# Expert stage of an AdaLN block: GpSimd's program unrolled, index copies dropped, token row and routing weights gathered together

## The chip, the cores and the metric

The kernel runs on one core of a Trainium2 chip. The metric is device time in microseconds (us) for one execution; lower is better. A core has five engines with their own instruction streams, which meet only at semaphores: TensorE (PE; its weight loads are listed as PEld), VectorE (DVE), ScalarE (ACT), GpSimd (POOL) and SyncE (SP). A name with a q (PEq, POOLq) is that engine's sequencer.

## The reference, cut to what matters

The input is 2 sequences of 2048 tokens with 512 features. The block computes, in float32:

```python
h = layernorm(x) * (1 + ca) + sa
x = x + ga * attention(h)                        # 16 heads, 4 key/value groups, ALiBi on sqrt(distance)
h = layernorm(x) * (1 + cb) + sb                 # "h2" in the kernel
scores = h @ gate_w.T + gate_b + bias            # 8 experts
top_scores, top_idx = top_k(scores, 2)
comb = one_hot(top_idx) weighted by softmax(top_scores)      # [token, expert]
hid = silu(einsum('td,ehd->teh', h, w1) + b1)    # 352 hidden features per expert
y = einsum('teh,edh->ted', hid, w2) + b2
x = x + gb * einsum('ted,te->td', y, comb)
```

`sa, ca, ga, sb, cb, gb` are rows of a modulation computed from a small vector per sequence.

## The kernel before, in words

Five stages run one after the other, separated by barriers: modulation, projections, attention, `mix_and_gate` (output projection, residual, second layer norm, gate scores), `route`, and `run_experts`. The change is in the last stage and in how the two before it leave their data.

`mix_and_gate` writes the residual x1 into `out` and the normed h2 into `h2_dram` (L1004, on ScalarE's queue, one write per tile of 128 tokens). `h2_dram` has 4096 rows of 512 float32. The norm on VectorE waits for such a write to land before it reuses the tile (L942, L943).

`route` counts tokens per expert, gives every (token, expert) pair a slot, pads each expert's slots to a multiple of 128, and so makes 72 slot tiles (`ST`), each with one expert. It leaves in SBUF `slot_token` (which token a slot reads), `slot_row` (which row of `out` it adds to) and `tile_expert` (the expert of a tile). The routing weights of a token, 16 float32 (2 sequences x 8 experts, zero where not chosen), go to their own `weight_dram` (L1114, SyncE).

`run_experts` takes the 72 tiles in order. For tile k:

- GpSimd `gather` (L1506 to L1518), called 4 tiles ahead (`RX` is 4): it waits for TensorE's transposes of tile k-4, copies the 128 token numbers into `where` (L1510), waits for the copy, then issues two indirect DMAs: the token rows of h2 into `xt` (L1513), and their 16 weights into `weight` (L1516).
- TensorE transposes the tile into `tx` (L1362), ScalarE copies that to `xtt` (L1418).
- TensorE `up`: reads the expert's number into a register (L1367), waits, multiplies by w1 into `pz` (L1371). VectorE adds b1 (L1464), ScalarE takes tanh (L1431), VectorE makes silu's product `hz` (L1469).
- TensorE `turn` transposes `hz` (L1380), ScalarE copies it to `hzt` (L1424), TensorE `down` reads the number again and multiplies by w2 into `py` (L1389).
- VectorE makes `yb` (L1476), multiplies it by the token's weight for either sequence and by gb (L1482, twice), waits until the scatter of tile k-2 has landed (L1488, `ys` has 2 buffers) and adds the two parts into `ys` (L1490).
- GpSimd `add` (L1520 to L1530): copies the row numbers into `goal` (L1522), waits for the copy, for `ys`, and for the landing of the scatter before it (L1526), and issues an indirect DMA that adds `ys` to rows of `out` (L1528).

A token occurs in two tiles, so two scatters can touch the same row, and each waits for the one before it. One loop turn holds `BODY` = 8 tiles: TensorE's order in it is `turn(k)`, `transposes(k+2)`, `up(k+1)`, `down(k)` (L1393 to L1400); VectorE's `hidden(k+1)`, `output(k)`; GpSimd's `gather(k+4)`, `add(k)`. `apart` (L38) is a semaphore increment on the engine itself, set between a wait and an instruction.

Of the kernel before, what the change touches and what calls it, by code (L numbers as in the profile page):

```python
# [34 lines left out]
ROWS = ST * P  # L35


def apart(engine, sem):  # L38


    engine.sem_inc(sem, 1)  # L41
# [748 lines left out]
def mix_and_gate(nc, x, o_dram, wo_t, gate_w_t, gate_b, gate_bias, ident, rows_bc, top_v, top_i, out, h2_dram,  # L790
# [6 lines left out]
    with ExitStack() as ctx:  # L797
# [39 lines left out]
        with nc.Block() as block:  # L837
# [150 lines left out]
            @block.scalar  # L988
            def _(act):
                act.sem_inc(ht_done, RT)  # L990
                for landed in x1_out + h_out:
                    act.sem_inc(landed, 16)

                def transposed(n, l):
                    k = n * BODY + l
                    act.wait_ge(tp_done, RH + k + 1)

                    act.wait_ge(gate_done, k + 1)
                    nc.scalar.activation(ht[:, l % RT, :, :], tp[l % RT][:], ACT.Copy).then_inc(ht_done, 1)

                    act.wait_ge(x1_done, RP + k + 1)
                    act.dma_start(out[bass.ds(k * P, P), :], xt[:, l % RX, :]).then_inc(x1_out[l % RX], 16)
                    act.wait_ge(h_done, k + 1)
                    act.dma_start(h2_dram[bass.ds(k * P, P), :], hn[:, l % RH, :]).then_inc(h_out[l % RH], 16)  # L1004

                def body(n, more):
                    for u in range(2):
                        for j in range(SUP):
                            transposed(n, u * SUP + j)
                            if j == 0 and (u == 0 or more):  # L1010
                                ln.root(nc, act, n * 2 + u + 1)
# [11 lines left out]
def route(nc, top_v, top_i, before, experts, tile_start, slot_number, row_step, positions, ident, tile_expert,  # L1023
          slot_token, slot_row, weight_dram, fetch):
# [11 lines left out]
    with ExitStack() as ctx:  # L1036
# [64 lines left out]
        with nc.Block() as block:  # L1101

            @block.sync
            def _(sp):
# [9 lines left out]
                sp.dma_start(weight_dram.rearrange("(t p) n -> p t n", p=P),  # L1114
# [174 lines left out]
def run_experts(nc, ident, w1, w2, b1, b2, weights_in, tile_expert, slot_token, slot_row, rows_bc, h2_dram,  # L1289
                weight_dram, out):  # L1290


    RX, RY, RW = 4, 2, 8
    BODY = 8
    LAST = ST // BODY - 1
    PADH = len(HC) * P
    with ExitStack() as ctx:
        m = Mem(nc, ctx)
        idn = m.sb("e_idn", [P, P])
        xt = m.sb("e_xt", [P, RX, DM])  # L1300
# [5 lines left out]
        where = m.sb("e_where", [P, RW], U32)  # L1306
        goal = m.sb("e_goal", [P, RX], U32)
        weight = m.sb("e_weight", [P, RW, B * E])
# [21 lines left out]
        where_done = m.sem("e_where_done")  # L1330
        goal_done = m.sem("e_goal_done")
        weight_in = [m.sem(f"weight_in{k}") for k in range(RW)]
# [7 lines left out]
        with nc.Block() as block:  # L1340
# [7 lines left out]
            def _(pe):  # L1348
                pe.sem_inc(tx_done, RX)  # L1349
# [4 lines left out]
                for s in weights_in:  # L1354
                    pe.wait_ge(*s)

# [8 lines left out]
                def up(n, l):  # L1365
                    k = n * BODY + l
                    e = nc.tensor.value_load(tile_expert[0:1, bass.ds(k, 1)], min_val=0, max_val=E - 1)  # L1367
# [15 lines left out]
                def down(n, l):  # L1383
                    k = n * BODY + l
                    e = nc.tensor.value_load(tile_expert[0:1, bass.ds(k, 1)], min_val=0, max_val=E - 1)
# [7 lines left out]
                def body(n, more):  # L1393
                    for l in range(BODY):
                        turn(n, l)
                        if l < BODY - 2 or more:
                            transposes(*ahead(n, l, 2))
                        if l < BODY - 1 or more:
                            up(*ahead(n, l, 1))
                        down(n, l)  # L1400

                transposes(0, 0)
                transposes(0, 1)
                up(0, 0)
# [5 lines left out]
            def _(act):  # L1410
# [3 lines left out]
                def input_copy(n, l):  # L1414
                    k = n * BODY + l
                    act.wait_ge(tx_done, RX + k + 1)
# [32 lines left out]
            def _(dve):  # L1449
# [22 lines left out]
                def output(n, l, first):  # L1472
# [6 lines left out]
                    dve.wait_ge(weight_in[l], (n + 1) * 16)  # L1479
                    dve.wait_ge(bias_done, 2 + k + 1)  # L1480
                    for b in range(B):
                        nc.vector.scalar_tensor_tensor(out=part[:, b, :], in0=yb[:],  # L1482
                                                       scalar=weight[:, l, bass.ds(e + b * E, 1)],
# [21 lines left out]
            def _(pool):  # L1505
                def gather(n, l):  # L1506
                    k = n * BODY + l
                    pool.wait_ge(tx_done, k + 1)
                    apart(pool, m.passed)
                    nc.gpsimd.tensor_copy(where[:, l:l + 1], slot_token[:, bass.ds(k, 1)]).then_inc(where_done, 1)  # L1510
                    pool.wait_ge(where_done, k + 1)
                    apart(pool, m.passed)
                    pool.indirect_dma_start(xt[:, l % RX, :], None, h2_dram,  # L1513
                                            bass.IndirectOffsetOnAxis(ap=where[:, l:l + 1], axis=0),
                                            bounds_check=NT * P - 1, oob_is_err=False).then_inc(x_in[l % RX], 16)
                    pool.indirect_dma_start(weight[:, l, :], None, weight_dram,  # L1516
                                            bass.IndirectOffsetOnAxis(ap=where[:, l:l + 1], axis=0),
                                            bounds_check=NT * P - 1, oob_is_err=False).then_inc(weight_in[l], 16)  # L1518
# [12 lines left out]

                def body(n, more, first):
                    for l in range(BODY):
                        if l < BODY - RX or more:
                            gather(*ahead(n, l, RX))
                        add(n, l, first)

                for l in range(RX):
                    gather(0, l)
                body(0, True, True)  # L1540
                with pool.Fori(1, LAST) as n:
                    body(n, True, False)
                body(LAST, False, False)


def build(nc, x, wq_t, wk_t, wv_t, wo_t, gate_w_t, gate_b, gate_bias, w1_t, b1, w2_t, b2, c_t, wmod,
# [8 lines left out]
    h2_dram = scratch("h2_dram", (NT * P, DM))  # L1555
    weight_dram = scratch("weight_dram", (NT * P, B * E))

    with ExitStack() as ctx:
# [33 lines left out]
        with ExitStack() as inner:  # L1592
# [20 lines left out]
            with nc.Block() as block:  # L1613

                @block.vector
                def _(dve):
# [6 lines left out]
                  tile_expert, slot_token, slot_row, weight_dram, fetch_down)  # L1623

            run_experts(nc, ident, w1, w2, b1_bc, b2_bc, weights_in, tile_expert, slot_token, slot_row, rows_bc,
                        h2_dram, weight_dram, out)
# [44 lines left out]
```

## Time and profile before

| | us |
|---|---|
| median of 3 runs (2202.53 to 2206.88) | 2206.84 |
| the profiled execution | 2202.01 |
| its span | 2200.2 |
| mean granted TensorE clock, of full speed | 0.951 |
| PE busy / DVE / ACT / POOL | 1936.1 / 1518.8 / 1219.8 / 412.5 |
| first expert instruction on GpSimd, in the span | 1694.25 |
| start of the last scatter | 2192.13 |

The span is the time from the first to the last instruction on record. Busy time is given for each engine, and engines run beside each other, so the column doesn't add up to the span. "Idle before <- X" names what an instruction's engine waited for; "issue" is time in which it waited for nothing that the profile shows. The landing time of a DMA is counted from the start of the instruction that issues it. A matmul's row covers several passes merged (xN).

### The profile page before, as it was taken

What the parts mean: (1) busy time and instruction counts of PE and PEld (TensorE: products, weight loads), DVE (VectorE), ACT (ScalarE), POOL (GpSimd) and SP (SyncE); (2) the same over time, 40 slices, a digit from 0 to 9 for tenths busy, and PEclk for the clock granted to TensorE, in tenths of its full rate; (3) what the DMA queues carried; (4) which work ended last, traced back from release to release, by engine and by line L of the source; (5) the groups of instructions that cost most, each with busy time, mean ns of one, the idle gap of its engine ahead of it and who ended that gap; (6) DMA issues with size and microseconds to landing.
All of it is one profiled execution on the core that took longest, in us unless ns stands there. A gap on an engine that the chain in (4) does not pass through costs nothing. (4 is left out here: it accounts for less than half of the span.)

```text
span 2200.2 us, 49942 instructions
## 1 busy us (share of the span) xinstructions
PE 1936.1 (88%) x17520; PEld 1372.8 (62%) x17521; DVE 1518.8 (69%) x3313; ACT 1219.8 (55%) x2287; POOL 412.5 (19%) x556
## 2 busy tenths in 40 slices
PE   2999599999999999999999999779954999999996
PEld 0555378777777787877877778635542555555553
DVE  3554288888888888887888888657756555555554
ACT  1222288888888888888888888601115222222221
POOL 0000000000000000000000000000001566666664
PEclk7999699999999999999999999989955999999998
DMA  7453412111121211111212111066663344444454
GB/s 259 153 162 115 126 38 53 46 48 47 28 69 28 66 28 47 48 47 28 66 28 67 43 32 28 11 199 223 226 223 84 65 83 78 80 79 83 78 80 61
DMA packets 121529, 184.58 MB, mean 84 GB/s; under 512 B 20620, under 2 KB 72972, under 8 KB 118552
## 3 DMA queue, kind: packets, MB, share of 16 engines
q1 hardware_dynamic: 78072, 97.48, 15.9%
q0 software_dynamic: 22528, 46.75, 11.5%
q10 hardware_dynamic: 20736, 37.76, 4.8%
q8 instruction: 124, 2.03, 0.4%
q14 instruction: 69, 0.57, 0.1%
HBM read 116.63 MB, written 65.30 MB: 83 GB/s over the span
## 5 line engine op out<-in xcount | busy, mean ns | idle before, releaser
L669 ACT ACTIVATE a_xs<-a_xs,a_mn 128x1664 f32<-128x1664 f32 (+15 forms) x512 | 614.5, 1202 | 97.6 <-DVE a_mn L620 96.1
L746 PE MATMUL a_t<-a_idn,a_xs 128*128 128x128 f32 x4352 | 632.5, 277 | 14.5 <-ACT a_rt L691 9.9
L620 DVE CUSTOM_DVE_ANT_0 a_xs<-a_s,a_dist 128x1024 f32<-128x1024 f32 (+7 forms) x512 | 503.4, 987 | 188.8 <-PE a_s L721 185.9
L746 PEld LDWEIGHTS a_t<-a_idn,a_xs 128*128 128x128 f32 x4352 | 496.7, 141 | 126.7 <-issue 32.3
L721 PE MATMUL a_s<-a_kp,a_qp 128*128 128x512 f32 (+3 forms) x1280 | 448.4, 416 | 52.2 <-DVE a_mn L620 33.1
L685 ACT ACTIVATE a_pt<-a_t 128x512 f32<-128x512 f32 x704 | 398.3, 589 | 79.8 <-PE a_t L746 79.1
L630 DVE COPY a_pt<-a_t 128x512 f32<-128x512 f32 x384 | 264.0, 687 | 43.1 <-PE a_t L746 42.8
L758 PE MATMUL a_o<-a_pt,v_all 128*32 128x128 f32 x8704 | 290.7, 275 | 0.0
L586 POOL COPY a_recw<-a_rec 128x256 f32<-128x256 f32 x64 | 25.7, 402 | 1311.8 <-DVE a_rec L636 1311.8
L721 PEld LDWEIGHTS a_s<-a_kp,a_qp 128*128 128x128 f32 x1280 | 205.1, 192 | 79.6 <-DVE a_mn L620 59.9
L758 PEld LDWEIGHTS a_o<-a_pt,v_all 128*32 128x32 f32 x8704 | 221.9, 109 | 48.9 <-issue 37.1
L1371 PE MATMUL e_pz<-w,e_xtt 128*128 x576 | 193.9, 480 | 24.2 <-issue 23.9
L620 DVE CUSTOM_DVE_ANT_0 a_xs<-a_s,a_dist,a_mn 128x1024 f32<-128x1024 f32 (+7 forms) x256 | 207.1, 809 | 1.1 <-PE a_s L721 1.0
L1389 PE MATMUL e_py<-w,e_hzt 128*128 x432 | 197.2, 592 | 0.7 <-ACT e_hzt L1424 0.7
L1431 ACT ACTIVATE e_th<-e_z 128x352 f32<-128x352 f32 x72 | 35.7, 496 | 226.4 <-DVE e_z L1464 226.4
L1371 PEld LDWEIGHTS e_pz<-w,e_xtt 128*128 128x128 f32 x576 | 106.2, 194 | 88.1 <-issue 44.1
L880 PE MATMUL g_pp<-g_wo,g_ot 128*128 (+1 forms) x256 | 120.2, 618 | 29.9 <-DVE g_wo L924 23.6
L1528 POOL DMA_INDIRECT out<-e_ys,e_goal x72 | 117.8, 1636 | 93.0 <-POOL e_goal L1522 59.0
L1389 PEld LDWEIGHTS e_py<-w,e_hzt 128*128 128x128 f32 x432 | 82.0, 190 | 84.8 <-issue 69.8
L1510 POOL COPY e_where<-slot_token 128x1 uint32 (+1 forms) x72 | 66.6, 925 | 272.5 <-PEq L1349 272.5
L422 PE MATMUL p_po<-p_ht,p_wq 128*128 128x512 f32 x256 | 116.4, 600 | 0.8 <-ACT p_ht L341 0.8
L1482 DVE SCALAR_TENSOR_TENSOR e_part<-e_yb,e_weight,rows_bc 128x512 f32<-128x512 f32 x144 | 101.9, 748 | 15.8 <-DVE e_yb L1476 15.8
(145 smaller groups left out, 1724.7 us busy)
## 6 DMA issues: line engine op xcount, KB each, us to landing
a_qp<-q_dram SPq DMA_DIRECT2D x256, 128.0 KB, 3.2
p_xt<-x SPq DMA_DIRECT2D x32, 256.0 KB, 3.2
q_dram<-p_hi ACTq DMA_DIRECT2D x32, 256.0 KB, 2.5
q_dram<-p_lo ACTq DMA_DIRECT2D x32, 256.0 KB, 2.8
a_kp<-k_dram SPq DMA_DIRECT2D x32, 256.0 KB, 5.6
o_dram<-a_os POOLq DMA_DIRECT2D x128, 64.0 KB, 1.8
g_ot<-o_dram SPq DMA_DIRECT2D x32, 256.0 KB, 4.0
g_xt<-x SPq DMA_DIRECT2D x32, 256.0 KB, 2.8
```

The lines of the kernel that those rows point to most:

```text
L422: last = nc.tensor.matmul(po[bank][:], w, ht[:, u, c, :], start=(c == 0), stop=(c == C - 1))
L620: nc.vector.tensor_tensor_reduce(out=xs[:, n % XR, r, row:row + b - a], in0=sp_ps[hs % 2][:, 0:b - a], in1=dst[:, off + a:off + b], scale= ...
L630: nc.vector.tensor_copy(pt[:, s % PR, :], bank(n, b)[:]).then_inc(copied["D"], 1)
L669: nc.scalar.activation(xs[:, n % XR, r, a:b], xs[:, n % XR, r, a:b], ACT.Exp, scale=-1.0, bias=mn[:, n % XR, r, 1 + small:2 + small], accu ...
L685: nc.scalar.activation(pt[:, s % PR, :], bank(n, b)[:], ACT.Copy).then_inc(copied["A"], 1)
L721: last = nc.tensor.matmul(sp_ps[hs % 2][:, c - a:e - a], qp[:, pair.load % 2, r, h // 2, qb % 2 * P:(qb % 2 + 1) * P], kp[:, pair.u % 2, c ...
L746: last = nc.tensor.transpose(bank(n, b)[:, r * P:(r + 1) * P], xs[:, n % XR, r, b * P:(b + 1) * P], idn[:])
L758: last = nc.tensor.matmul(op[r * D:(r + 1) * D, small, :], v_all[:, pair.batch * NB + c, pair.group * D:(pair.group + 1) * D], pt[:, s % P ...
L880: last = nc.tensor.matmul(pp[l % RP][:], ot[:, l % RO, g, :], w, start=(g == 0), stop=(g == G - 1))
L1371: last = nc.tensor.matmul(pz[l % 2][:, 0:HF], xtt[:, l % 2, c, :], w1[:, c, bass.ds(e * HF, HF)], start=(c == 0), stop=(c == C - 1))
L1389: last = nc.tensor.matmul(py[l % 2][:], hzt[:, l % 2, c * P:(c + 1) * P], w2[:, c, bass.ds(e * DM, DM)], start=(c == 0), stop=(c == len(HC ...
L1528: pool.indirect_dma_start(out, bass.IndirectOffsetOnAxis(ap=goal[:, l % RX:l % RX + 1], axis=0), ys[:, l % RY, :], None, bounds_check=(NT ...
```

## The change

Token row and weights lie side by side in DRAM: `h2_dram` gets rows of 528 float32 (`ROW`), the norm fills the first 512, `route` the last 16, and `weight_dram` is gone. GpSimd's program is written out for all 72 tiles in place of a loop; each gather and scatter takes its numbers straight from a column of `slot_token` or `slot_row`; there is one gather per tile. A gather is issued 5 tiles ahead (`LEAD`) into 6 buffers, and, as `xt` now holds the weights too, waits also for the `ys` of the tile whose buffer it takes. TensorE reads the expert's number for `up` before `turn`. The loops of the other engines hold 12 tiles in place of 8.

```diff
+ROW = DM + B * E
@@ mix_and_gate
-                    act.dma_start(h2_dram[bass.ds(k * P, P), :], hn[:, l % RH, :]).then_inc(h_out[l % RH], 16)
+                    act.dma_start(h2_dram[bass.ds(k * P, P), 0:DM], hn[:, l % RH, :]).then_inc(h_out[l % RH], 16)
@@ route
-                sp.dma_start(weight_dram.rearrange("(t p) n -> p t n", p=P),
+                sp.dma_start(h2_dram[:, DM:ROW].rearrange("(t p) n -> p t n", p=P),
@@ run_experts
-    RX, RY, RW = 4, 2, 8
-    BODY = 8
+    RX, RY = 6, 2
+    BODY = 12
+    LEAD = 5
-        xt = m.sb("e_xt", [P, RX, DM])
+        xt = m.sb("e_xt", [P, RX, ROW])
@@ tensor
-                pe.sem_inc(tx_done, RX)
+                def expert_of(n, l):
+                    k = n * BODY + l
+                    return nc.tensor.value_load(tile_expert[0:1, bass.ds(k, 1)], min_val=0, max_val=E - 1)
...
                 def body(n, more):
                     for l in range(BODY):
+                        if l < BODY - 1 or more:
+                            e = expert_of(*ahead(n, l, 1))
                         turn(n, l)
                         if l < BODY - 2 or more:
                             transposes(*ahead(n, l, 2))
                         if l < BODY - 1 or more:
-                            up(*ahead(n, l, 1))
+                            up(*ahead(n, l, 1), e)
                         down(n, l)
@@ scalar
-                    act.wait_ge(tx_done, RX + k + 1)
+                    act.wait_ge(tx_done, k + 1)
@@ vector
-                    dve.wait_ge(weight_in[l], (n + 1) * 16)
+                    dve.wait_ge(x_in[l % RX], (n * (BODY // RX) + l // RX + 1) * 16)
-                                                       scalar=weight[:, l, bass.ds(e + b * E, 1)],
+                                                       scalar=xt[:, l % RX, bass.ds(e + (DM + b * E), 1)],
@@ gpsimd
-                def gather(n, l):
-                    k = n * BODY + l
-                    pool.wait_ge(tx_done, k + 1)
-                    apart(pool, m.passed)
-                    nc.gpsimd.tensor_copy(where[:, l:l + 1], slot_token[:, bass.ds(k, 1)]).then_inc(where_done, 1)
-                    pool.wait_ge(where_done, k + 1)
-                    apart(pool, m.passed)
-                    pool.indirect_dma_start(xt[:, l % RX, :], None, h2_dram,
-                                            bass.IndirectOffsetOnAxis(ap=where[:, l:l + 1], axis=0),
-                                            bounds_check=NT * P - 1, oob_is_err=False).then_inc(x_in[l % RX], 16)
-                    pool.indirect_dma_start(weight[:, l, :], None, weight_dram,
-                                            bass.IndirectOffsetOnAxis(ap=where[:, l:l + 1], axis=0),
-                                            bounds_check=NT * P - 1, oob_is_err=False).then_inc(weight_in[l], 16)
+                def gather(k):
+                    if k >= RX:
+                        pool.wait_ge(tx_done, k - RX + 1)
+                        pool.wait_ge(y_done, k - RX + 1)
+                        apart(pool, m.passed)
+                    pool.indirect_dma_start(xt[:, k % RX, :], None, h2_dram,
+                                            bass.IndirectOffsetOnAxis(ap=slot_token[:, k:k + 1], axis=0),
+                                            bounds_check=NT * P - 1, oob_is_err=False).then_inc(x_in[k % RX], 16)
-                def add(n, l, first):
-                    k = n * BODY + l
-                    nc.gpsimd.tensor_copy(goal[:, l % RX:l % RX + 1], slot_row[:, bass.ds(k, 1)]).then_inc(goal_done, 1)
-                    pool.wait_ge(goal_done, k + 1)
+                def add(k):
                     pool.wait_ge(y_done, k + 1)
-                    if l or not first:
+                    if k:
                         pool.wait_ge(y_out, k * 16)
                     apart(pool, m.passed)
-                    pool.indirect_dma_start(out, bass.IndirectOffsetOnAxis(ap=goal[:, l % RX:l % RX + 1], axis=0),
-                                            ys[:, l % RY, :], None, bounds_check=(NT + 1) * P - 1, oob_is_err=True,
+                    pool.indirect_dma_start(out, bass.IndirectOffsetOnAxis(ap=slot_row[:, k:k + 1], axis=0),
+                                            ys[:, k % RY, :], None, bounds_check=(NT + 1) * P - 1, oob_is_err=True,
                                             compute_op=ALU.add).then_inc(y_out, 16)
...
+                for k in range(LEAD):
+                    gather(k)
+                for k in range(ST):
+                    if k + LEAD < ST:
+                        gather(k + LEAD)
+                    add(k)
```

## Rows read from the trace of the kernel before

**Rows 1.** Windows view; columns PE, PEld, DVE, ACT, POOL busy, PEclk, DMA share, GB/s.
```profile
1900.00:2000.00 100.00, 91.09 (x312) 50.91 (x311) 57.09 (x89) 23.17 (x44) 66.14 (x75) 0.98 0.46 79
2169.00:2192.00 23.00, 14.44 (x46) 7.37 (x44) 13.24 (x20) 3.06 (x6) 8.11 (x8) 0.93 0.38 46
```

**Rows 2.** The chain that ended last, shares by line, from 1700 on.
```profile
by line: issue 34.8%; POOL out L1528 17.2%; POOL e_weight L1516 10.8%; POOL e_where L1510 6.4%; POOL e_xt L1513 5.4%; DMA out<-e_ys,e_goal 4.8%; PE e_pz L1371 4.1%; DMA e_xt<-h_dram,e_where 2.9%; POOL e_goal L1522 2.9%; PE e_py L1389 2.6%; 
```

**Rows 3.** Timeline of GpSimd, one tile: start, duration, line, names, idle before.
```profile
2135.43 1.62 POOL L1528 DMA_INDIRECT out<-e_ys,e_goal  x1 [0.99 <-POOL e_goal L1522]
2136.54 0.80 POOL L1510 COPY e_where<-slot_token 128x1 uint32 x1
2138.22 1.07 POOL L1513 DMA_INDIRECT e_xt<-h_dram,e_where  x1 [0.88 <-POOL e_where L1510]
2139.59 1.00 POOL L1516 DMA_INDIRECT e_weight<-weight_dram,e_where  x1 [0.31 <-issue]
2140.59 0.20 POOL L1522 COPY e_goal<-slot_row 128x1 uint32 x1
2141.78 1.62 POOL L1528 DMA_INDIRECT out<-e_ys,e_goal  x1 [0.99 <-POOL e_goal L1522]
```

**Rows 4.** Timeline of GpSimd: the first scatter, and the tail's scatters.
```profile
1722.37 1.62 POOL L1528 DMA_INDIRECT out<-e_ys,e_goal  x1 [10.39 <-DVE e_ys L1490]
...
2168.96 1.62 POOL L1528 DMA_INDIRECT out<-e_ys,e_goal  x1 [0.94 <-POOL e_goal L1522]
2174.62 1.58 POOL L1528 DMA_INDIRECT out<-e_ys,e_goal  x1 [3.31 <-DMA out<-e_ys,e_goal]
...
2192.13 1.57 POOL L1528 DMA_INDIRECT out<-e_ys,e_goal  x1 [4.06 <-DMA out<-e_ys,e_goal]
```

**Rows 5.** View of L1528: landing of all 72 scatters, then the one at 2135.43.
```profile
DMA to landing us min/median/max: 4.6/4.9/5.3
...
DMA to landing us min/median/max: 4.8/4.8/4.8
```

**Rows 6.** Views of L1513 and L1516: landing of the row and the weight gathers.
```profile
DMA to landing us min/median/max: 3.3/3.5/4.2
...
DMA to landing us min/median/max: 2.5/2.6/3.5
```

**Rows 7.** Timeline of TensorE: a tile without a wait, and a tile's `up` with one.
```profile
1724.81 2.63 PE L1371 MATMUL e_pz<-w,e_xtt 128*128 x8
...
1729.85 0.49 PE L1380 MATMUL e_th<-e_idn,e_hz 128*128 128x128 f32 x3
1730.62 2.53 PE L1371 MATMUL e_pz<-w,e_xtt 128*128 x8
1735.56 0.49 PE L1380 MATMUL e_th<-e_idn,e_hz 128*128 128x128 f32 x3
```

**Rows 8.** Waits view of the expert stage, 1700 to 2192: us, times, longest.
```profile
PE e_pz L1371 <- issue: 23.9, 62, 0.5
POOL out L1528 <- issue: 6.7, 6, 1.3
```

**Rows 9.** Timeline: start of the expert stage.
```profile
1694.25 0.19 POOL L1510 COPY e_where<-slot_token 128x1 uint32<-128x1 uint32 x1 [272.53 <-PEq L1349]
1695.43 1.08 POOL L1513 DMA_INDIRECT e_xt<-h_dram,e_where  x1 [1.00 <-POOL e_where L1510]
1699.24 1.02 POOL L1513 DMA_INDIRECT e_xt<-h_dram,e_where  x1 [1.20 <-issue]
1703.72 4.56 PE L1371 MATMUL e_pz<-w,e_xtt 128*128 x8
```

**Rows 10.** Waits views: VectorE on the h2 write, SyncE on the weight write.
```profile
DVE g_hn L121 <- DMA h_dram<-g_hn: 14.6, 10, 2.1
SPq L1101 <- DMA weight_dram<-r_weights: 13.5, 1, 13.5
```

**Rows 11.** View of tile weight_dram: issue of its write.
```profile
L1114 SPq DMA_DIRECT2D weight_dram<-r_weights x1: 377/377/377, 1652.5 to 1652.5; - x1
```

More of the change, by code:

```diff
@@ L34 @@
 ST = ROUTES // P + E
-ROWS = ST * P
+ROW = DM + B * E
 def apart(engine, sem):
@@ L1023, in route @@
 def route(nc, top_v, top_i, before, experts, tile_start, slot_number, row_step, positions, ident, tile_expert,
-          slot_token, slot_row, weight_dram, fetch):
+          slot_token, slot_row, h2_dram, fetch):
     TILES = 3
@@ L1289, in run_experts @@
 def run_experts(nc, ident, w1, w2, b1, b2, weights_in, tile_expert, slot_token, slot_row, rows_bc, h2_dram,
-                weight_dram, out):
-    RX, RY, RW = 4, 2, 8
-    BODY = 8
+                out):
+    RX, RY = 6, 2
+    BODY = 12
+    LEAD = 5
     LAST = ST // BODY - 1
@@ L1305, in run_experts @@
         hzt = m.sb("e_hzt", [P, 2, PADH])
-        where = m.sb("e_where", [P, RW], U32)
-        goal = m.sb("e_goal", [P, RX], U32)
-        weight = m.sb("e_weight", [P, RW, B * E])
         yb = m.sb("e_yb", [P, DM])
@@ L1329, in run_experts @@
         y_done = m.sem("y_done")
-        where_done = m.sem("e_where_done")
-        goal_done = m.sem("e_goal_done")
-        weight_in = [m.sem(f"weight_in{k}") for k in range(RW)]
         bias_done = m.sem("e_bias_done")
@@ L1363, in transposes, with up @@
                     last.then_inc(tx_done, 1)
-                def up(n, l):
+                def up(n, l, e):
                     k = n * BODY + l
-                    e = nc.tensor.value_load(tile_expert[0:1, bass.ds(k, 1)], min_val=0, max_val=E - 1)
                     pe.wait_ge(xtt_done, 2 + k + 1)
@@ L1384, in down @@
                     k = n * BODY + l
-                    e = nc.tensor.value_load(tile_expert[0:1, bass.ds(k, 1)], min_val=0, max_val=E - 1)
+                    e = expert_of(n, l)
                     pe.wait_ge(hzt_done, 2 + k + 1)
@@ L1398, in body @@
                         if l < BODY - 1 or more:
-                            up(*ahead(n, l, 1))
+                            up(*ahead(n, l, 1), e)
                         down(n, l)
+                e = expert_of(0, 0)
                 transposes(0, 0)
                 transposes(0, 1)
-                up(0, 0)
+                up(0, 0, e)
                 with pe.Fori(0, LAST) as n:
@@ L1530, in add @@
                                             compute_op=ALU.add).then_inc(y_out, 16)
[L1532 to L1542, printed above, removed]
@@ L1543, in _ @@
-                body(LAST, False, False)
+                for k in range(LEAD):
[4 more added lines that the diff above has]
+                    add(k)
 def build(nc, x, wq_t, wk_t, wv_t, wo_t, gate_w_t, gate_b, gate_bias, w1_t, b1, w2_t, b2, c_t, wmod,
@@ L1554, in build @@
     o_dram = scratch("o_dram", (UNITS, NB, P, P))
-    h2_dram = scratch("h2_dram", (NT * P, DM))
-    weight_dram = scratch("weight_dram", (NT * P, B * E))
+    h2_dram = scratch("h2_dram", (NT * P, ROW))
     with ExitStack() as ctx:
@@ L1622, in build @@
             route(nc, top_v, top_i, before, experts, tile_start, slot_number, row_step, positions, ident,
-                  tile_expert, slot_token, slot_row, weight_dram, fetch_down)
+                  tile_expert, slot_token, slot_row, h2_dram, fetch_down)
             run_experts(nc, ident, w1, w2, b1_bc, b2_bc, weights_in, tile_expert, slot_token, slot_row, rows_bc,
-                        h2_dram, weight_dram, out)
+                        h2_dram, out)
 def kernel(L0_attn_x, L0_attn_Wq, L0_attn_Wk, L0_attn_Wv, L0_attn_Wo, L0_ffn_gate_w, L0_ffn_gate_b, L0_ffn_bias,
```

## The prediction

> **What bounds the kernel now.** I looked first at the windows view, to find which engine is full where the change is made. In the expert stage no engine is: PE 91%, GpSimd 66%, DVE 57%, with the DMA engines at 46% and the granted clock at 0.98 [rows 1]. So a handshake is the limit, and the chain of waits says whose: from 1700 on it runs through GpSimd's own lines (scatter, weight gather, index copy, row gather, goal copy) and "issue" time between them, 77% together; PE's matmuls hold under 7% [rows 2]. The timeline of one tile shows why a 66% busy engine can be the bound: GpSimd goes from scatter to copy to gather to gather to copy to scatter with no gap but 0.88, 0.31 and 0.99 us, which are hand-overs inside its own program [rows 3]. That tile takes 2141.78 - 2135.43 = 6.35 us; over the stage, first scatter to last, it is (2192.13 - 1722.37) / 71 = 6.62 us a tile [rows 4]. TensorE needs less: where its data is there, a tile takes 1735.56 - 1729.85 = 5.71 us [rows 7].
>
> There is a second chain just below. A scatter waits for the landing of the one before. In the tail GpSimd has nothing else to do, and yet scatters are 5.66 us apart at first and (2192.13 - 2168.96) / 4 = 5.79 us on average, each ended by the DMA's landing [rows 4]. So three limits lie close together: GpSimd's program 6.6, the scatter chain 5.8, TensorE 5.7.
>
> **The change part by part.** The sum is made per tile, because everything in the loop recurs 72 times.
>
> GpSimd's program. Removed per tile: the where copy and the hand-over behind it (2138.22 - 2136.54 = 1.68 us), the weight gather with its gap (0.31 + 1.00 = 1.31), and the goal copy with its hand-over (0.20 + 0.99) [rows 3]. A wait and `apart` stay in front of both DMAs, so I keep a hand-over of about 0.95 before each, though part of it may go: 1.62 + 0.95 + 1.07 + 0.95 = 4.6 us. With hand-overs of only 0.31 it would be 3.6. Either way GpSimd drops below the other two limits, so these 2 us are not all won; the next limit takes over.
>
> The scatter chain. In the stream a scatter lands 4.9 us after its start (4.6 to 5.3) [rows 5], and in the tail the next one starts 5.79 - 4.83 = 0.96 after the landing, if I take 4.8 to 4.9 for it; nothing of this is removed (y_out, `apart` and the DMA stay). That is 4.9 + 0.96 = 5.86 us. What moves is the gather behind it: now it starts 2138.22 - 2135.43 = 2.79 us after the scatter [rows 3], after the change 1.62 + 0.3 to 0.95, so 1.9 to 2.6. The scatter beside which it was 2.79 landed in 4.8, no later than the others [rows 5], and the next scatter, issued 5.9 us on, finds the gather landed (2.6 + 3.5 = 6.1 at most, while a scatter's own data moves later than its issue) [rows 6]. The tail, with no gather at all, gives 5.79 as the lower end; for the upper I take a landing of 5.3, the slowest on record: 6.3. I choose 5.9, nearest to the median landing.
>
> TensorE. Its floor is 5.71. Before `up` it often stands 0.3 to 0.5 us: 23.9 us in 62 times [rows 8], the tile at 1724.81 being one such; that is the place of the register read that the change moves ahead of `turn`. There the end of `down(k-1)`, with its weight loads queued, can cover it. If it is covered fully the cycle is 5.71; if it shows in its new place as it did in the old, 5.71 + 23.9 / 62 = 6.10. Beside a 5.9 chain a covered read is worth nothing more. I take 5.75. Waits for rows of `xt` end, since a gather now has some four cycles for its 3.5 us.
>
> VectorE. Its wait for the weight becomes a wait for `xt`, which TensorE needed long before: nothing. Its 57% [rows 1] grow to 57 x 6.6 / 5.9 = 64%. The added wait of a gather, y_done of tile k-1, stands ahead of scatter k on GpSimd; but scatter k-1, already issued, needed the same event, so it is met: nothing. Likewise `tx_done`, older still. Queued behind it are only scatter k and later gathers.
>
> The merged gather. Its rows grow from 2048 to 2112 bytes. Bounds: no longer than now, 3.5, and at most both together, 3.5 + 2.6 [rows 6]. With five tiles of lead (29 us) none of this reaches the path; I take 3.5. Rows of 528 floats in DRAM cost the h2 write nothing that I can see; the norm waits for it 14.6 us in all [rows 10], so I bound it by half of that either way, take 0 and keep ±7 us for the range. The weight write, issued at 1652.5 and waited for 13.5 us [rows 10, 11], has the rest of `route` to land in, to about 1692, so some 26 us of cover; only a threefold landing would show.
>
> The start. Now gather 0 starts at 1695.43, after the copy at 1694.25, and gather 1 at 1699.24 [rows 9]. With neither copy nor weight gather between, gather 0 starts about 1694.5 and gather 1 1.37 later, at 1695.9. `up(0)` stands behind the transposes of tile 1, so it gains 3.3 us, and with it the first scatter: 1722.4 - 3.3 = 1719.1.
>
> The sum. First scatter 1719.1, plus 71 x 5.9 = 418.9, is 2138.0; from the last scatter's start to the end of the span stays 2200.2 - 2192.1 = 8.1; outside the span 1.8. Together 2147.9, against the profiled execution's own 2202.01: 54 us less. The median shown is 4.8 us above that execution, the lowest run 0.5; I add 2 and say 2150.
>
> A rule on what a DMA costs bears on the largest term. The trace's scatter of 128 rows of 2048 bytes takes 4.9 us to land [rows 5]. The Trainium skill (DMA: Bandwidth & Descriptors, "Anatomy of one DMA — SWDGE (gpsimd) path") gives about 2.0 us plus bytes / 436e3, an estimate of 2.6 us for these 256 KB, and the chain would be 3.6 a tile and no limit; the trace disagrees, and the tail shows the chain to be real. By the same page 8 KB more in a gather would cost 0.02 us, an estimate.
>
> **The rivals.**
> TensorE is the bound, the chain runs freer: if the hand-over before a scatter shrinks once no copy stands near it (0.31, as between the two gathers, in place of 0.96 [rows 3]), the chain is 5.2 and TensorE's 5.75 decides: 1719.1 + 408.3 + 8.1 + 1.8 = 2137.3, with the same 2 added 2139. For it speak the 5.66 of the tail; against it that the tail's hand-overs have no copy just before them either.
> Something costs 6.1 to 6.4: the read's gap in its new place (6.10), or a landing of 5.3 beside a gather that overlaps it more (6.3). 71 x 6.1 = 433.1 gives 2162 without and 2164 with the 2; 6.4 gives 2185.
> The scatter chain gets worse than today: if the gather issued right behind a scatter delays that scatter's landing to its own, the chain is 2.6 + 3.5 + 0.95 = 7.05 us, 71 x 7.05 = 500.6, total 2229.6, or 2232. It decides from the point where a landing exceeds 6.62 - 0.96 = 5.66 us. Against it stands the tile of rows 3, where the gather began 2 us before the scatter landed and the scatter was on time. On this the Trainium skill (same page, "Queues, rings and completion order") says that the completion increment lands only after every earlier write of that DMA engine; the gather comes later than the scatter, so by that rule too this rival is unlikely.
> The change does not do what it says: a program written out for 72 tiles is fetched once and never reused. GpSimd shows 6 unexplained stalls before a scatter, 6.7 us in all, in the looped program [rows 8]. If each tile had one of 1.1 us on the chain, 5.9 + 1.1 = 7.0: no gain, about 2228. A straight program has no branch, and GpSimd has over 1 us of slack in each tile to run ahead in, so I give it little.
>
> **How the numbers follow.** The chain near 5.9 (5.8 to 6.05, 2143 to 2161) has 0.52. TensorE's bound, 2134 to 2143: 0.20. 6.05 to 6.5: 0.20, up to 2192. Landing delayed or fetch-bound, slower than before or equal: 0.05. A few hundredths are left for a faster case below 2134. The range of 8 in 10 is 2134 to 2177. A time within 0.2% (4.4 us) of 2206.84 can't be told from no change; it gets 0.02, slower 0.04, faster 0.94.
>
> **What would show it.** In the changed kernel's trace: scatter starts 5.9 us apart over the whole stage, with "idle before <- DMA out" of some 1.5 to 3 us at most of the 72 (today only in the tail); landing of scatters still 4.9, that of gathers 3.5; the chain of waits nearly all DMA and scatter, GpSimd busy a bit under 50%; PE at 97% of the stage with the clock at 1.00, and no wait for `xt` after the first tiles; "issue" before `up` gone or under 5 us. I am wrong if scatters wait for `ys` instead (TensorE bounds), if they land later than 5.3, or if GpSimd's stalls are "issue". Another step would fail if the first scatter starts later than 1720, or if mix_and_gate's end moves.

## The result and the profile after

The changed kernel takes 2139.54 us (median of 4 runs, 2136.05 to 2140.32), the kernel before 2206.26 (4 runs): ratio 0.970, 95% interval 0.968 to 0.972, or 67 us less. The profiled execution of the changed kernel took 2139.16 us, against 2202.01 before. The forecast was 2150 with a range of 2134 to 2177.

The windows view of the changed kernel in the expert stage; columns as in [rows 1]:

```profile
1900.00:2000.00 100.00, 99.92 (x363) 57.42 (x362) 66.51 (x105) 25.90 (x51) 48.99 (x35) 1.00 0.54 92
```

TensorE went from 91% to 99.9% of this stretch, GpSimd from 66% to 49%. The same 576 multiplications of `up` are now in a shorter stage, with no idle time in front of them: here is their group and that of the scatters, from the costliest groups of the profile's page.

```profile
L1368 PE MATMUL e_pz<-w,e_xtt 128*128 x576 | 183.7, 462 | 0.0
...
L1520 POOL DMA_INDIRECT out<-e_ys,slot_row x72 | 115.1, 1598 | 207.1 <-DMA out<-e_ys,slot_row 175.6
```

The second row names what GpSimd now stands for: the landing of the scatter before. The waits view of the changed kernel, from 1700 on (us in total, times, longest), says how often, and shows what is left of the two waits of [rows 8]:

```profile
POOL out L1520 <- DMA out<-e_ys,slot_row: 175.6, 66, 4.6
POOL out L1520 <- DVE e_ys L1490: 21.8, 3, 14.9
POOL out L1520 <- issue: 9.7, 3, 3.9
PE e_tx L1360 <- DMA e_xt<-h_dram,slot_token: 8.7, 2, 7.5
PEld e_pz L1368 <- issue: 1.0, 4, 0.2
```

66 of 72 scatters wait for a landing; before, that was so only in the tail [rows 4]. The label goes by the event that ended last, and it is the least certain part of such a row. In a second profile of the same kernel (after_again, below) the split is another:

```profile
POOL out L1520 <- DMA out<-e_ys,slot_row: 105.1, 39, 3.4
POOL out L1520 <- issue: 51.4, 18, 3.8
```

The gaps themselves are alike there, 2.7 us in the median under the first label and 2.8 under the second, and the scatters keep their pace, so I read both as the wait for the landing. TensorE waits for rows of `xt` twice, both in the first fill. The timeline of GpSimd for one tile, to be read beside [rows 3], then the stage's start and its last scatter, to be read beside [rows 4, 9]:

```profile
1742.69 1.59 POOL L1520 DMA_INDIRECT out<-e_ys,slot_row  x1 [2.38 <-DMA out<-e_ys,slot_row]
1744.59 1.44 POOL L1511 DMA_INDIRECT e_xt<-h_dram,slot_token  x1 [0.30 <-issue]
1748.31 1.58 POOL L1520 DMA_INDIRECT out<-e_ys,slot_row  x1 [2.29 <-DMA out<-e_ys,slot_row]
...
1696.33 1.09 POOL L1511 DMA_INDIRECT e_xt<-h_dram,slot_token  x1 [274.38 <-PEq L1345]
1697.72 1.03 POOL L1511 DMA_INDIRECT e_xt<-h_dram,slot_token  x1 [0.30 <-issue]
1718.91 1.62 POOL L1520 DMA_INDIRECT out<-e_ys,slot_row  x1 [14.92 <-DVE e_ys L1490]
...
2129.10 1.55 POOL L1520 DMA_INDIRECT out<-e_ys,slot_row  x1 [3.94 <-issue]
```

Five instructions a tile have become two, and the gap in front of the scatter, 2.3 us, is waiting. From first scatter to last it is (2129.10 - 1718.91) / 71 = 5.777 us a tile, where it was 6.616. The difference, 0.839 x 71 = 59.6 us, plus 1722.37 - 1718.91 = 3.5 us at the start, is the gain in the span, 62.8, to 0.3 us.

One may ask how the scatters can be the limit when TensorE is 99.9% busy. TensorE doesn't stop for them: `ys` has two buffers, and that lets it drift ahead. From one `turn` to the next it takes 5.73 us in the mean, the scatters 5.78. The `ys` of the first tile ends 0.97 us before its scatter starts, a bare hand-over; that of the last tile ends at 2123.48, 5.62 us before its scatter:

```profile
2122.79 0.69 DVE L1490 TENSOR_TENSOR e_ys<-e_part 128x512 f32<-128x512 f32 x1 [0.91 <-DMA out<-e_ys,slot_row]
```

In the median that distance is 2.2 us, and only 3 of the 72 scatters start within 1.3 us of their own `ys`. So the scatters don't wait for data; but the lag that they pile up over the stage, 5.62 - 0.97 = 4.65 us, is about all that a faster chain could still win.

Landing times of the 72 scatters and then the 72 gathers (views of L1520 and L1511):

```profile
DMA to landing us min/median/max: 4.6/4.8/5.7
...
DMA to landing us min/median/max: 3.5/4.4/5.1
```

The scatter lands as before [rows 5]. The gather, issued 0.3 us behind it, now takes 4.4 us where it took 3.5 [rows 6]: where the two meet, it is the later one that pays. The wider row is not the reason: 0.3 us behind a scatter that only writes (e7, below) the same gather lands in 3.5 us.

### The profile page after: what moved, and what is told of

It reads as the page before. It is cut to its first block and busy times, and to the rows that moved or that the text cites. A ratio compares the mean times of both kernels' runs of the same rounds, so it can differ in the third digit from the quotient of the medians.

```text
span 2137.4 us, 49163 instructions
## 1 busy us (share of the span) xinstructions
PE 1909.9 (89%) x17520; PEld 1369.9 (64%) x17521; DVE 1519.8 (71%) x3313; ACT 1215.9 (57%) x2287; POOL 300.0 (14%) x340
## 5 line engine op out<-in xcount | busy, mean ns | idle before, releaser
L1368 PE MATMUL e_pz<-w,e_xtt 128*128 x576 | 183.7, 462 | 0.0
L1520 POOL DMA_INDIRECT out<-e_ys,slot_row x72 | 115.1, 1598 | 207.1 <-DMA out<-e_ys,slot_row 175.6
L1511 POOL DMA_INDIRECT e_xt<-h_dram,slot_token x72 | 90.5, 1257 | 296.0 <-PEq L1345 274.4
L1482 DVE SCALAR_TENSOR_TENSOR e_part<-e_yb,e_xt,rows_bc 128x512 f32<-128x512 f32 x144 | 102.0, 749 | 16.2 <-DVE e_yb L1476 16.2
```

The costliest lines, as they stand in the source:

```text
L1520: pool.indirect_dma_start(out, bass.IndirectOffsetOnAxis(ap=slot_row[:, k:k + 1], axis=0), ys[:, k % RY, :], None, bounds_check=(NT + 1) * ...
```

## The experiments

Scatter spacing below is always last scatter minus first over 71, from the timeline of the profiled execution; with halves it is taken between first halves. Ratios are to the kernel before on the same chip. Theory: the limit was GpSimd's program and is now the scatter chain, landing plus hand-over, with TensorE 0.06 us a tile behind it. e5, e7, e11 and e12 were executed once each, under the profiler: enough for differences of 39 or 220 us, not for 3 or 4. Rival: the limit is now TensorE, and the scatters wait for landings only because they come one tile late.

**Two parts of the change alone: the read of the expert's number.** First taken back, then done alone.

```diff
@@ changed kernel, tensor: body
-                        if l < BODY - 1 or more:
-                            e = expert_of(*ahead(n, l, 1))
                         turn(n, l)
...
-                            up(*ahead(n, l, 1), e)
+                            up(*ahead(n, l, 1))        # reads the number itself
@@ kernel before, the reverse of it
```

> The changed kernel with the expert number read inside up again, between the transposes and the multiplication. Theory A (the gap before up is the read's own latency, wherever it stands late): the 0.33 to 0.37 us gap returns on most tiles, TensorE's tile goes from 5.71 to about 6.05, past the scatter chain's 5.78, and the time rises by 71 x 0.27 = 19 us, to about 2159. Theory B (the gap was there only because TensorE caught up with its data, and with rows always there the sequencer runs ahead and covers the read): no change, 2138 to 2141.

> The kernel before with only the read of the expert number moved ahead of turn. GpSimd's program of 6.6 us a tile is the limit by every theory that I hold, so the time stays at 2202 to 2207, and only the idle time of TensorE moves from before up to before the transposes. If TensorE were the limit after all it would fall by up to 24 us.

Taken back: 2144.54 us (2143.41 to 2147.11), ratio 0.972 (0.970 to 0.974), spacing 5.811. That overlaps the changed kernel's own 0.969 to 0.973 (its second measurement, below). Done alone: 2209.0 us, ratio 1.0006 (0.9996 to 1.0015). The gap before `up` in the waits view, of the kernel before and then of the one with the read taken back; it is the row of the weight loads (PEld), since the second kernel has no such row for PE at all:

```profile
PEld e_pz L1371 <- issue: 44.1, 84, 0.7
```

```profile
PEld e_pz L1369 <- issue: 6.3, 25, 0.4
```

Then TensorE's wait for its rows, in the kernel before and in the one with the read moved alone:

```profile
PE e_tx L1362 <- DMA e_xt<-h_dram,e_where: 12.5, 20, 2.5
```

```profile
PE e_tx L1362 <- DMA e_xt<-h_dram,e_where: 61.7, 64, 8.0
```

Where the rows are there in time, the read in its old place holds up the weight loads 25 times (6.3 us) and not 84 times (44.1 us), and PE's own 62 gaps of [rows 8] are gone; so theory B is mostly right, and the gap before `up` was largely a follower of the late rows. A little is left: from `turn` to `turn` the median tile takes 5.75 us here and 5.71 in the changed kernel, and 37 of 72 scatters, not 3, start within 1.3 us of their own `ys`. Here TensorE is level with the chain. In the kernel before, moving the read only turned idle time before `up` into idle time before the transposes (12.5 us to 61.7), because the rows come when GpSimd's program lets them. This part of the change is worth between 0 and 5 us, not separable from nothing.

**One gather alone, and two gathers in the unrolled program.**

```diff
@@ e3: kernel before (loop of 8, index copies), the weights in the rows of h2_dram
-    RX, RY, RW = 4, 2, 8
+    RX, RY, RW, LEAD = 8, 2, 8, 5
...
+                    pool.wait_ge(y_done, k + 1)
-                    pool.indirect_dma_start(weight[:, l, :], None, weight_dram, ...
@@ e4: changed kernel, weight_dram back
+                    pool.indirect_dma_start(weight[:, k % RX, :], None, weight_dram,
+                                            bass.IndirectOffsetOnAxis(ap=slot_token[:, k:k + 1], axis=0), ...
```

> The kernel before (loops of 8, index copies, read in up) with one gather per tile into 8 buffers, issued 5 ahead. Theory A (GpSimd's program is a sum of its pieces, and taking out 1.31 us brings it to 5.3, under the scatter chain): scatters 5.8 us apart, or 6.0 if the read's gap shows, 2202 - 71 x 0.84 = 2143, or 2158. Theory B (the hand-overs behind the index copies, and the loop, were what counted): the scatters stay at 6.2 or more, over 2170.

> The changed kernel with the weights gathered by themselves again from a dense tensor, in the unrolled program without index copies. By the pieces GpSimd needs 1.6 + 0.3 + 1.2 + 0.3 + 1.0 + 0.95 = 5.35 us a tile, under the chain: the time stays at 2138 to 2142, and each of the two removals alone would have been enough. If instead the second gather's 128 short rows get in the way of the scatter's landing, it is landing over 4.9 and time over 2145. The h2 rows lie dense again, so the expert stage should start some 1 us earlier than in the changed kernel if their pitch is what delayed it.

One gather alone: 2150.03 us, ratio 0.974 (0.972 to 0.976), spacing 5.908. Two gathers, no copies, no loop: 2144.95 us (2138.1 to 2146.92), 3 us above what was expected, ratio 0.972 (0.971 to 0.974), spacing 5.760 in the profiled execution, which was the fastest of the four. GpSimd's timeline, e3 first:

```profile
1905.03 1.86 POOL L1526 DMA_INDIRECT out<-e_ys,e_goal  x1 [1.55 <-DMA out<-e_ys,e_goal]
1906.37 0.72 POOL L1511 COPY e_where<-slot_token 128x1 uint32 x1
1908.00 1.33 POOL L1514 DMA_INDIRECT e_xt<-h_dram,e_where  x1 [0.91 <-POOL e_where L1511]
1909.32 0.20 POOL L1520 COPY e_goal<-slot_row 128x1 uint32 x1
1911.07 1.62 POOL L1526 DMA_INDIRECT out<-e_ys,e_goal  x1 [1.54 <-DMA out<-e_ys,e_goal]
```

```profile
1905.40 1.61 POOL L1526 DMA_INDIRECT out<-e_ys,slot_row  x1 [1.06 <-issue]
1907.32 1.56 POOL L1514 DMA_INDIRECT e_xt<-h_dram,slot_token  x1 [0.30 <-issue]
1909.19 1.00 POOL L1517 DMA_INDIRECT e_weight<-weight_dram,slot_token  x1 [0.31 <-issue]
1910.96 1.61 POOL L1526 DMA_INDIRECT out<-e_ys,slot_row  x1 [0.78 <-issue]
```

Either removal brings GpSimd's sum under the chain: 57 us and 62 us alone, 65 to 67 together, not 119. Both kernels also carry the lead of 5 tiles and more buffers, which were not tried alone. The trace before speaks against a share of theirs: between the first scatter and the tail GpSimd waits 2.2 us in all for another engine or a landing, the rest of its gaps follow its own instructions, so leave to gather earlier had nothing to shorten. In e3 59 of 72 scatters wait for a landing, most of them briefly. In e4 the weight gather ends only 0.78 to 1.06 us before the next scatter, and still no time is lost in the mean. The 7 to 9 us by which e3 stays behind the changed kernel are a spacing that is 0.1 us wider: 10 scatters have a gap put down to nothing (19.1 us) and one landing took 6.7. That was not followed further.

**The pace with TensorE lighter, and with the chain lighter.** In e5 `down` takes two chunks of three; in e8 each scatter becomes two of 256 columns with a semaphore each; in e7 TensorE is light and the scatter writes and does not add.

```diff
@@ e5 and e7
-                    for c in range(len(HC)):
+                    for c in range(len(HC) - 1):
@@ e7
-                                            compute_op=ALU.add).then_inc(y_out, 16)
+                                            ).then_inc(y_out, 16)
@@ e8
+                    for half, landed in ((0, y_out), (1, y_out2)):
+                        if k:
+                            pool.wait_ge(landed, k * 16)
+                        apart(pool, m.passed)
+                        pool.indirect_dma_start(out.rearrange("r (h n) -> (r h) n", h=2),
+                                                bass.IndirectOffsetOnAxis(ap=rows2[:, half, k:k + 1], axis=0),
+                                                ys[:, k % RY, half * (DM // 2):(half + 1) * (DM // 2)], None, ...
```

> The changed kernel itself once more, on the chip of the kernels beside it, so that they have a number to stand against: 2137 to 2145, scatters 5.76 to 5.79 us apart.

> The changed kernel with down multiplying only two of its three chunks of hidden features, so TensorE's tile should take 5.71 - 2 x 0.43 = 4.85 us; the output lacks the third chunk's part. Theory A (the scatter chain is the limit, TensorE just below it): scatters still 5.7 to 5.8 us apart, the time falls by at most 5 us, to 2134 to 2140. Theory B (TensorE is the limit and the scatters only follow it): the time falls until the next limit, by up to 60 us. If the chain has slack that its waits hide, the scatters come 5.3 to 5.6 apart and the time falls by 15 to 30 us.

> The changed kernel with each scatter cut into two of 256 columns, each with a chain of its own, so that one half's landing runs beside the other half's issue; row numbers for the halves are made once on VectorE. If the landing of a half is near 4 us, neither chain is a limit, and TensorE's 5.71 decides: 2139 - 71 x 0.06 - up to 4 us at the end, 2131 to 2136. Against it: GpSimd then issues 1.6 + 1.6 + 1.25 us with hand-overs of 0.3 to 0.95, 5.4 to 6.3 a tile; at 6.3 it is the limit itself and the time is 2175.

> The changed kernel with down on two of three chunks and the scatter writing in place of adding (both change the output). Theory A (the chain is landing plus hand-over, and the add in the DMA is what makes the landing long): the landing falls from 4.8 to about 3.5, the chain to 4.5, and TensorE's 4.85 decides: scatters 4.9 to 5.1 apart, time 2139 - 71 x 0.8 = 2075 to 2090. Theory B (something else paces the scatters near 5.75, GpSimd's program or the queue of the gathers): the time stays near the 2136 of the light kernel.

> The scatter in halves once more, in more rounds, because its lead of 4.4 us on the changed kernel beside it is near what a measurement tells. If the chain was the last limit and TensorE is now alone, its ratio to the kernel before is 0.966 to 0.969, below the changed kernel's 0.970 to 0.971; if the lead was chance, the ratio comes out at 0.970 or above.

The changed kernel again: 2140.45 us (2139.13 to 2143.95), ratio 0.971 (0.969 to 0.973), spacing 5.800. Light `down`: 2136.26 us, spacing 5.750. With 0.85 us of work a tile taken off TensorE (60 us over the stage), 4.2 us of 2140 go. What scatters and `ys` wait for, in the waits view of e5:

```profile
POOL out L1520 <- DVE e_ys L1490: 188.5, 62, 14.0
DVE e_ys L1490 <- DMA out<-e_ys,slot_row: 35.3, 57, 2.3
```

GpSimd's wait is now put down to `ys`, but to the wrong tile's. The `ys` of tile 33, the scatter of tile 32 and that of tile 33, on the timeline of e5:

```profile
1901.52 0.69 DVE L1490 TENSOR_TENSOR e_ys<-e_part 128x512 f32<-128x512 f32 x1 [0.51 <-DMA out<-e_ys,slot_row]
1902.30 1.61 POOL L1520 DMA_INDIRECT out<-e_ys,slot_row  x1 [2.70 <-DVE e_ys L1490]
1907.85 1.59 POOL L1520 DMA_INDIRECT out<-e_ys,slot_row  x1 [2.60 <-DVE e_ys L1490]
```

That `ys` ends at 1902.21, 0.09 us before a scatter, where a `ys` that is waited for ends some 0.95 before it; its own scatter starts 5.6 us later (median 5.8). The landing of scatter 31 released both scatter 32 and, as the buffer came free (L1488), the `ys` of tile 33; so it is in 57 tiles. TensorE is a whole tile ahead and held by the chain through its buffers. It is not what paces the changed kernel.

Halves: 2136.0 us (2132.02 to 2138.46) and again 2137.03 (2132.12 to 2137.88), ratio 0.9685 both times (0.966 to 0.971, 0.967 to 0.970). A half lands in 3.8 us (median). The time between two tiles' first halves is 5.69 us in the mean of the stage and 5.71 in the median, TensorE's pace. On the timeline of e8_again, with the `ys` of the first tile shown:

```profile
1902.63 0.69 DVE L1497 TENSOR_TENSOR e_ys<-e_part 128x512 f32<-128x512 f32 x1
1904.21 1.58 POOL L1530 DMA_INDIRECT out<-e_ys,e_rows  x1 [0.66 <-issue]
1906.10 1.56 POOL L1530 DMA_INDIRECT out<-e_ys,e_rows  x1 [0.31 <-issue]
1907.96 1.30 POOL L1518 DMA_INDIRECT e_xt<-h_dram,slot_token  x1 [0.30 <-issue]
1909.92 1.58 POOL L1530 DMA_INDIRECT out<-e_ys,e_rows  x1 [0.66 <-issue]
```

The first half starts 0.9 us after its own `ys` has ended, and in both profiles at least 70 of 72 start within 1.3 us of it, where the changed kernel had 3: now the scatter does wait for its data. So with the chain out of the way the stage runs at TensorE's 5.71, and it gains what lies between 5.78 and 5.71: 71 x 0.07 = 5 us by that, near the 4.65 of lag found above; between the medians on one chip it is 4.4. By time alone this stays unproven, as the intervals overlap those of the changed kernel; the change of what the scatters wait for does not. GpSimd is 78% busy here and has little left.

Light and plain: 2097.58 us, spacing 5.196, landing 2.8 us. Only with both lighter does the stage speed up, 39 us beyond e5. In e5 and e7 TensorE's work is the same and the landing differs, 4.8 against 2.8, so what e7 has over e5 is the chain. My 2075 to 2090 was too low: TensorE's light tile is 4.85 by the sum, but from `turn` to `turn` it came at 5.18 (median), with this in front of each `turn`:

```profile
PEld e_th L1377 <- DVE e_hz L1469: 72.2, 72, 2.4
```

That is the path multiplication, bias, tanh, product, back to TensorE. All 72 scatters start within 1.3 us of their own `ys`, so the chain is not the limit there; what the new limit is was not followed further.

**The lead.** Three shapes of it.

```diff
-    RX, RY = 6, 2
+    RX, RY = 4, 2        # e10; e11 and e12 keep 6
-    LEAD = 5
+    LEAD = 3             # e10, e11; e12 has 4
```

> The changed kernel with 4 buffers and a lead of 3 tiles in place of 6 and 5. A gather lands 4.4 us after its start and three tiles are 17 us, so by my account of the change the lead is worth nothing: the same time as the changed kernel beside it, within 3 us. If the depth hides the occasional slow landing, TensorE shows waits for the rows and the time is 5 to 10 us more.

> The changed kernel with a lead of 3 but all 6 buffers, so that the buffer wait of a gather is long met. Theory A (a lead of 3 cost 221 us because in GpSimd's one program gather k+2 stands behind scatter k-2, which waits for ys of k-2; y to scatter 0.95, scatter to gather 1.88, gather to rows 4.1 us): the same stalls, scatters 8.9 us apart, 2360. Theory B (the wait that the merged gather adds, for the ys of the tile whose buffer it takes, did it): no stalls, 2140.

> A lead of 4 with 6 buffers. Under theory A a gather's rows come some 10 to 12 us after the start of the tile behind whose scatter it stands, and with a lead of 4 TensorE has 11.4 us: on the edge, scatters 5.8 to 6.3 apart, 2142 to 2180. Under theory B as the changed kernel, 2137 to 2142.

A lead of 3 with 4 buffers: 2361.41 us (2360.13 to 2362.45), ratio 1.071 (1.069 to 1.073), against an expectation of no change. With 6 buffers: 2358.64 us, spacing 8.88. With a lead of 4: 2139.21 us, spacing 5.801. One stall on the timeline of e10:

```profile
1955.73 0.69 DVE L1490 TENSOR_TENSOR e_ys<-e_part 128x512 f32<-128x512 f32 x1
...
1957.37 1.58 POOL L1520 DMA_INDIRECT out<-e_ys,slot_row  x1 [8.70 <-DVE e_ys L1490]
...
1959.25 1.05 POOL L1511 DMA_INDIRECT e_xt<-h_dram,slot_token  x1 [0.30 <-issue]
...
1963.34 1.12 PE L1360 MATMUL e_tx<-e_idn,e_xt 128*128 128x128 f32 x4 [4.10 <-DMA e_xt<-h_dram,slot_token]
```

From the end of `ys` at 1956.42 to the transposes it is 6.9 us: 0.95 hand-over, 1.88 for the scatter, 4.1 for the rows. GpSimd runs its program in order, so a gather stands behind the scatter ahead of it, and that scatter behind its `ys`. With a lead of 3 the rows for the transposes in tile k's body stand behind the `ys` of tile k-2. Past the first fill TensorE stood 34 times, about every other tile, for 4.1 to 5.4 us. The buffers do not matter (e11), the place in the program does.

The stalls are only two thirds of the loss. The lines view of PE from 1720 on, e10 first, then the changed kernel:

```profile
L1368 PE MATMUL e_pz<-w,e_xtt 128*128 x552 | 231.2, 575 | 0.0
L1360 PE MATMUL e_tx<-e_idn,e_xt 128*128 128x128 f32 x272 | 54.7, 336 | 152.9 <-DMA e_xt<-h_dram,slot_token 152.9
```

```profile
L1368 PE MATMUL e_pz<-w,e_xtt 128*128 x552 | 174.7, 459 | 0.0
L1360 PE MATMUL e_tx<-e_idn,e_xt 128*128 128x128 f32 x272 | 40.8, 273 | 0.0
```

152.9 us are waiting; the same multiplications and transposes take 56.5 and 13.9 us longer. The sum, 223.3 us, is the whole difference between the two spans (2360.7 and 2137.4). The granted clock says why, in the windows view of e10 right behind the stall above and toward the end of the same tile's `up`:

```profile
1963.34:1965.30 1.96, 1.96 (x6) 1.59 (x7) 0.00 (x0) 0.60 (x1) 1.65 (x2) 0.50 0.00 0
1967.30:1968.30 1.00, 1.00 (x4) 0.57 (x3) 0.30 (x1) 0.00 (x0) 0.00 (x0) 1.00 0.62 146
```

After 4.1 us of standing TensorE comes back at 0.50 of full speed, the lower of its two levels, and is at 1.00 again in the second stretch; over the stage it has 0.88, in the changed kernel 0.99.

A step of lead is 5.71 us, more than the longest stall of 5.4, so a lead of 4 should leave next to nothing. The waits view of e12, from 1710 on, past the first fill:

```profile
PE e_tx L1360 <- DMA e_xt<-h_dram,slot_token: 2.6, 7, 0.9
```

So 4 is the edge, and a lead of 5 has 5.7 - 0.9, some 5 us, to spare. The time of e12 alone would fit theory B as well (2137 to 2142); it is e11, with six buffers and the stalls, that rules B out.

## Why the prediction was right, and where its steps were off

**What bounded before, and that the next limit takes over:** right. Removing 1.31 us, 2.9 us or both from GpSimd's program gave 57, 62 and 65 to 67 us (e3, e4, the changed kernel), which is what a sum cut off by a chain at 5.8 gives; moving TensorE's read alone gave nothing (e2).

**The chain as the new limit:** right, shown from both sides (e5: TensorE lighter, almost nothing; e8: chain lighter, down to TensorE's 5.71). The likeliest case was named as such. But the time did not show it: 2139.5 lies in the 2134 to 2143 that I had given to TensorE's bound (0.20) and outside the 2143 to 2161 of the chain (0.52), and the rival's own sum was 2139. The gap between the two limits is 0.07 us a tile, not 0.15, and the terms were too coarse to tell them apart by the total. What the scatters wait for told them apart.

**The size of its term:** 5.9 was put in, 5.777 came. 71 x 0.123 = 8.7 us, which is the whole distance between the sum, 2147.9, and the profiled execution, 2139.2. The step that was off is "I choose 5.9, nearest to the median landing": it took 4.9 + 0.96 and rounded up. The median landing after is 4.8, and in the row pair at 1742.69 and 1748.31 the spacing is 5.62. The lower end, the tail's 5.79 [rows 4], was a direct measurement of the very chain that was to bound, with its hand-over in it; it would have given 2140.1. The 2 us added toward the median were not needed either.

**GpSimd's hand-overs:** 0.95 before each DMA was kept; before the gather it is 0.30, though a wait and `apart` stand there. That is the gap that two gathers with no wait between them have (0.31 [rows 3]), so a wait that is met costs nothing here; the 0.9 us belong to an event just arriving. The sum of 4.6 fell to some 3.5 to 4.1 (1.59 + 0.30 + 1.26, and 0.3 to 0.95 before the scatter), with no effect on the time.

**The gather behind the scatter:** it didn't delay the scatter, so the slow rival fell; it was itself delayed to 4.4, where 3.5 was taken and up to 3.5 + 2.6 = 6.1 bounded.

**"With five tiles of lead (29 us) none of this reaches the path":** the outcome was right and the reason wrong. The lead isn't 29 us of cover. In an in-order program it is the distance to the scatter in front of the gather, and the spare is about 5 us. The same reading made me expect nothing of e10, which lost 221 us. It is the largest error of this study, and the range stayed true only because the change carried a lead of more than 3.

**The read moved ahead:** gap gone, as forecast: PE's 62 gaps to none, those of the weight loads from 84 to 4. But most of it would have gone without the move (e1).

**The start:** 1719.1 forecast, 1718.91 measured, by two errors that cancel. Gather 0 starts at 1696.33, not 1694.5; gather 1 follows 1.39 later, as said. The first scatter comes 22.6 us after gather 0, against 26.9 before and 24.6 forecast. The 2 us that nobody counted are in the first two `up`s: they take 4.56 and 4.05 us before and 3.86 and 2.53 after. The second one ran at a granted clock of 0.64 before and 1.00 after; ahead of the first, TensorE had stood 2.5 us for the rows of tile 1 before and 1.2 after. Of the late start, 0.25 us stand already at the first load of `mix_and_gate`, ahead of any edit. From that load to gather 0 it is 266.1 and 267.3 us in the two profiles of the changed kernel, 265.4 in the kernel before and 270.5 in e2, both of which have dense h2 rows. e4, dense too, has 267.6. So nothing can be said for or against a cost of the wider row pitch.

**Unrolled program and fetching:** no sign of it. Three gaps before a scatter are put down to "issue", where the kernel before has 6. The second profile has 18, but they are as long as the waits for a landing beside them (2.8 and 2.7 us in the median), and the spacing, 5.800, doesn't show them.

## What to carry to other kernels

When the engine that binds is cut, find the next chain in a place of the old trace where the first limit is absent (here the tail, where GpSimd had nothing else to do), and take its pace as measured there, not as a sum of medians. Removals on one engine don't add up: once the sum is under the next limit, the rest is slack, so test each alone before paying for both. Count a prefetch's lead from the instruction it stands behind in its engine's in-order program, and through what that one waits for; a lead in tiles alone doesn't tell, and one step of it was the difference between 2139 and 2359 us. Where a label of the waits view carries the argument, measure the distance from the named event to the instruction: here 0.95 us is a real release, and 0.09 us is a neighbour's.

## What the runs showed of the hardware

An indirect DMA that adds costs more at both ends than one that writes: for 128 rows of 2048 bytes the instruction takes 1.59 us on GpSimd against 1.03, and the landing is 4.8 us against 2.8 (e7). The estimate of 2.6 us that the prediction drew from the Trainium skill (DMA: Bandwidth & Descriptors, "Anatomy of one DMA — SWDGE (gpsimd) path") is near the plain scatter and 2.2 us short of the adding one.

Halving the columns of the adding scatter shortens its landing only from 4.8 to 3.8 us and leaves the issue at 1.58, so neither goes by bytes alone; the number of rows was never varied. And two indirect DMAs whose landings overlap cost the later one: a gather started 1.9 us after an adding scatter lands in 4.4 us (4.3 in the second profile), 2.8 us after one in 3.5 (the kernel before; 3.8 with the wider rows, 3.0 us after, in e3), and 1.3 us after a scatter that only writes in 3.5 (e7).

TensorE comes out of a stall of 4.1 us at half the granted clock (0.50) and has 1.00 again before that tile is over (e10). A stall of that length so costs about 2 us more than itself: 70 us on 34 stalls.
